# The first steps of an SSD stage: TensorE's projections held back, the split of x and the diagonals moved, output weights loaded later

## The edit

On TensorE the first B/C projection waits until dt has its bias, the second until the Ln is done, the third until ScalarE has read the banks of the first two; x of pair 0 waits until group 0's bank is read, and the sums are turned ahead of x of pair 0. The copy that makes `x.hi` moves from the head of ScalarE's stage to its step 1, and the subtraction that makes `x.lo` from the head of GpSimd's to its step 2. GpSimd's first two diagonals (`spread_d`) move behind the first two `take_off`. SyncE loads the first three output weights, and x of pair 2, behind the first loads of the sums.

```diff
--- before.py
+++ after.py
@@ -1527,16 +1527,17 @@
             for i in range(RING_IN):
                 for which in range(2):
                     load_in(i, which)
-            for i in range(RING_OUT):
-                load_out(i)
-            load_in(RING_IN, 0)
             sp.wait_ge(copied, 1)
             for b in range(1, NBATCH):
                 sp.dma_start(cum_dram[b].rearrange("t c (n h) -> (c n) t h", h=HB),
                              acum[:, :, b * HB:(b + 1) * HB]).then_inc(cum_stored, 16)
             sp.wait_ge(cum_stored, 16 * (NBATCH - 1))
             load_sums(1)
+            load_in(RING_IN, 0)
+            load_out(0)
             load_sums(2)
+            for i in range(1, RING_OUT):
+                load_out(i)
             for i in range(RING_IN, NPAIR + 1):
 
                 load_in(i, 1)
@@ -1570,9 +1571,13 @@
                 return mm
 
             def project_bc(r):
-                if r == BATCH_ROUNDS:
+                if r == 0:
                     pe.wait_ge(dt_biased, 1)
-                elif r > BATCH_ROUNDS:
+                elif r == 1:
+                    pe.wait_ge(log_done, 1)
+                elif r == BATCH_ROUNDS:
+                    pe.wait_ge(bc_tap0, 2 * BATCH_ROUNDS)
+                else:
                     pe.wait_ge(score_read, r)
                 project(bc_bank(r), lambda f, c: k.w_bc[:, f * SG + r, c, :]).then_inc(bc_mm, 1)
 
@@ -1657,13 +1662,15 @@
                 if i < NPAIR:
                     if i >= 2:
                         pe.wait_ge(conv, i - 1)
+                    elif i == 0:
+                        pe.wait_ge(bc_tap0, 2)
                     project_step(i, 0, X0 + i % 2).then_inc(x_mm, 1)
 
             def step(i, exists):
+                if i == 0:
+                    turn_sums()
                 if not is_early(i):
                     project_x(i)
-                if i == 0:
-                    turn_sums()
                 for r in at(i, 2 * STEPS):
                     project_bc(r)
                 if exists(1):
@@ -1776,13 +1783,14 @@
                     make_w_hi(i + 1, 1)
                 if is_early(i + 1):
                     x_tap(i + 1)
+                if i == 1:
+                    act.activation(whole(x.hi), whole(x.feat), ACT.Copy).then_inc(x_hi_made, 1)
                 if i % SB == (2 if i < SB else 1) and (i // SB + 1) * BATCH_ROUNDS < NQ:
                     exponentials((i // SB + 1) * BATCH_ROUNDS, BATCH_ROUNDS)
                 for r in at(i, 2 * STEPS):
                     bc_silu(r)
 
             k.wait(act)
-            act.activation(whole(x.hi), whole(x.feat), ACT.Copy).then_inc(x_hi_made, 1)
             link(act.activation(neg_a[:, :], k.head[:, 1:2], ACT.Exp))
             act.wait_ge(dt_mm, 1)
             act.activation(dt_f[:, :], psum[0:SH, BC, 0:TOK], ACT.Identity, bias=k.head[:, 0:1]).then_inc(dt_biased, 1)
@@ -1847,6 +1855,9 @@
             def step(i, exists):
                 for r in at(i, STEPS):
                     combine(r)
+                if i == BATCH_ROUNDS:
+                    pool.wait_ge(x_hi_made, 1)
+                    pool.tensor_tensor(whole(x.lo), whole(x.feat), whole(x.hi), ALU.subtract).then_inc(x_lo_made, 1)
                 if is_split(i + 1):
                     make_w_lo(pool, i + 1, 0)
                 if exists(2) and i - 2 < NPAIR - 1:
@@ -1860,17 +1871,15 @@
                         take_off(r)
 
             pool.memset(sq_sum[:, :, :], 0.0).then_inc(sq_added, 1)
-            pool.wait_ge(x_hi_made, 1)
-            pool.tensor_tensor(whole(x.lo), whole(x.feat), whole(x.hi), ALU.subtract).then_inc(x_lo_made, 1)
             k.first.wait(pool)
-            for c in range(QUAD // 2):
-                spread_d(c)
             pool.wait_ge(copied, 1)
             for r in range(BATCH_ROUNDS):
                 pool.tensor_tensor(cum_eye[:, r], heads(acum, r), k.eye_c[:, :].unsqueeze(1).unsqueeze(1).broadcast_to(CW),
                                    ALU.mult).then_inc(eye_made, 1)
             for r in range(BATCH_ROUNDS):
                 take_off(r)
+            for c in range(QUAD // 2):
+                spread_d(c)
             pool.wait_ge(copied, 3)
             for r in range(BATCH_ROUNDS):
                 scores_dt(r)
```

## What the kernel has to compute

```python
proj = input_states @ in_proj_w.T
gate, h_BC, dt = proj[..., :INTER], proj[..., INTER:INTER + CONV_DIM], proj[..., INTER + CONV_DIM:]
h_BC = silu(causal_conv(h_BC, conv_w, K=4) + conv_b)
hidden, Bx, Cx = ...                        # 64 heads x 64, 8 groups x 128 twice
dt2 = softplus(dt + dt_bias);  A = -exp(A_log)
A_cum = cumsum(A * dt2) within chunks of 32 tokens
M = (C_c . B_c) * exp(segsum(A_c))          # 32x32 per chunk and head
Yd = M @ (hid * dt2)
state = (B_c * exp(A_cum[-1] - A_cum)).T @ (hid * dt2)
Yoff = (C_c @ state) * exp(A_cum)           # the same chunk's state: no carry between chunks
y = Yd + Yoff + hid * D
yg = y * silu(gate)
return (norm_w * yg * rsqrt(mean(yg * yg) + EPS)) @ out_proj_w.T
```

## Baseline

| | |
|---|---|
| median of three runs | 424.98 us (424.89 to 425.13) |
| the profiled execution | 426.12 us |
| its span, slowest core | 424.4 us (the cores lie from 421.3 to 424.4 us) |
| granted TensorE clock, by core | 0.856 to 0.863 |
| busy, share of the span | TensorE 89%, VectorE 67%, ScalarE 57%, GpSimd 42% |
| VectorE's convolutions over x (L1892, 96 instructions) | 38.8 us busy |
| TensorE's x and z projections from unsplit weights (L1556, 96 instructions) | 28.3 us busy |

### Profiler output for the unedited kernel

The page is one execution under the profiler, slowest core; times in us unless marked ns, Lnnn a source line. Parts: engine busy times, 40 slices in busy tenths (PEclk is TensorE's granted clock), DMA queues, the critical chain, the costliest instruction groups (busy, mean ns, idle before and its releaser), DMA issues. The chain is left out here.

```text
span 424.4 us, 6859 instructions; the slowest of 8 cores (421.3 to 424.4 us)
## 1 busy us (share of the span) xinstructions
PE 377.8 (89%) x2324; PEld 292.5 (69%) x2324; DVE 286.3 (67%) x770; ACT 241.9 (57%) x548; POOL 177.6 (42%) x152
## 2 busy tenths in 40 slices
PE   5957987899799489799999999999999879999993
PEld 4542332388687377577888988998888578987672
DVE  1479999977866637999786698655366895434313
ACT  2598776504200147956669678776626688982221
POOL 0049989816100033594967677564202523000000
PEclk9885999999855588788888888888879999999998
DMA  6498500009900035511644733642007960000000
GB/s 129 157 284 252 175 0 1 0 4 247 334 36 4 0 79 145 129 61 64 123 100 125 175 76 101 148 103 70 6 1 205 268 141 3 0 2 2 0 1 14
DMA packets 27880, 39.93 MB, mean 94 GB/s; under 512 B 16076, under 2 KB 17900, under 8 KB 26733
## 3 DMA queue, kind: packets, MB, share of 16 engines
q1 hardware_dynamic: 27845, 39.49, 34.3%
HBM read 37.70 MB, written 0.21 MB: 89 GB/s over the span
## 5 line engine op out<-in xcount | busy, mean ns | idle before, releaser
L1892 DVE SCALAR_TENSOR_TENSOR s_acc<-psum,s_conv,s_acc 128x255 f32<-128x255 f32 (+2 forms) x96 | 38.8, 474 | 18.5 <-ACT s_acc L1708 18.5
L409 POOL TENSOR_TENSOR m_drive<-m_dtu,m_b_all 128x1024 f32<-128x1024 f32 x15 | 36.2, 2418 | 25.0 <-DVE m_dtu L662 25.0
L535 PE MATMUL psum<-m_read,ident 128*128 128x512 f32 x64 | 34.9, 674 | 11.0 <-DVE m_read L686 11.0
L1638 PE MATMUL psum<-s_ring_out,s_yg 128*128 128x256 f32 x128 | 37.2, 444 | 1.0 <-DVE s_yg L1947 1.0
L675 DVE TENSOR_TENSOR_SCAN m_state<-psum,m_drive 128x1024 f32<-128x1024 f32 x16 | 36.5, 2281 | 0.6 <-ACT psum L601 0.6
L601 ACT ACTIVATE psum<-m_dt,m_a 128x255 f32<-128x255 f32 x64 | 26.6, 463 | 10.2 <-DVE m_state L675 10.2
L1638 PEld LDWEIGHTS psum<-s_ring_out,s_yg 128*128 128x128 f32 x128 | 27.5, 224 | 5.9 <-issue 1.7
L535 PEld LDWEIGHTS psum<-m_read,ident 128*128 128x128 f32 x64 | 11.9, 206 | 26.6 <-DVE m_read L686 16.3
L1556 PE MATMUL psum<-x_feat,s_ring_in 128*128 128x256 f32 x96 | 28.3, 449 | 0.0
L1708 ACT ACTIVATE s_acc<-psum,s_conv 128x256 f32<-128x256 f32 x32 | 16.3, 559 | 19.4 <-PE psum L167 12.5
L1845 POOL TENSOR_TENSOR s_sq_sum<-s_sq_sum,s_sq 128x512 f32<-128x512 f32 x15 | 20.8, 1386 | 9.7 <-ACT s_sq L1762 9.5
(11 more groups left out here) (389 smaller groups left out, 1083.3 us busy)
## 6 DMA issues: line engine op xcount, KB each, us to landing
s_ring_in<-in_s_w_in SPq DMA_DIRECT2D x32, 256.0 KB, 3.7
x_w_gu<-in_x_w_gu SPq DMA_DIRECT2D x1, 4224.0 KB
s_ring_out<-in_s_w_out SPq DMA_DIRECT2D x16, 256.0 KB, 4.0
x_w_dn<-in_x_w_dn SPq DMA_DIRECT2D x1, 2112.0 KB
f_d_w<-in_f_d_w SPq DMA_DIRECT2D x2, 1024.0 KB, 12.6
m_b_all<-m_bc_dram SPq DMA_DIRECT2D x4, 512.0 KB, 6.0
s_w_bc<-in_s_w_bc SPq DMA_DIRECT2D x1, 2048.0 KB, 12.1
a_w_q<-in_a_w_q SPq DMA_DIRECT2D x1, 2048.0 KB, 17.6
```

What stands on the lines that cost most here:

```text
L409: return eng.tensor_tensor(drive[:, n % SLOTS, :, :], dtu[:, :, :], b_all[:, n, :].unsqueeze(1).broadcast_to([P, MC, TOK]), ALU.mult)
L535: mm = pe.matmul(psum[:, Y + h, :], sh.ident[:, :], read[:, n % 2, part, :].rearrange("p m n -> p (m n)"), start=False, stop=n == MS - 1, ...
L1638: mm = pe.matmul(bank(OUT)[:, t, :], yg[:, i % 2, f, t * P:(t + 1) * P], w_out[:, i % RING_OUT, f, :], start=i == 0 and t == 0 and f == 0, ...
L1892: ins = v.scalar_tensor_tensor(out=dst[:, f, back:SEQ], in0=bank(b)[:, f, 0:SEQ - back], scalar=k.conv[:, row, SK - 1 - back:SK - back], i ...
```

## Forecast, written ahead of the run

VectorE was taken to set the pace in the SSD stage's first 50 us, fed by TensorE. 425.0 + 1.7 (later first segments) - 0.6 (fuller clock) = 426.1 us, within 423.8 to 427.4.

## On the chip

Run time went down by 1.3%.

The kernel after takes 420.35 us (median of four executions), the kernel before 424.94 us: a ratio of 0.987 (95% interval 0.984 to 0.990), 1.3% faster.

The account below looks back on a forecast made before the run.

Parts of the forecast that it names:

- what the clock gives back: TensorE's first projections: two pauses may keep the full clock over three, 1.2 us; half counted, 0.6; at most 2.6.
- The later onset: Start of the SSD stage: the second B/C projection waits for the Ln, so the first segments come about 1.7 us later.
- what the turn of the sums gives back: TensorE, ahead of the x projection: turning the sums earlier takes away only a short wait.
- The moved work: x split, diagonals, output weights: they use idle time, given nothing; the 0.63 us copy's removal brings Ln's end to 159.60.
- TensorE's idle time ahead of the first turned pair: TensorE in the onset: its idle time of 3.03 us shrinks to about 2.
- the stretch near half clock behind it: TensorE behind that idle time: the stretch at 0.58 may go, counted at nothing.
- this stretch lies beside VectorE's chain: Onset: VectorE sets the pace, so losing TensorE's slow stretch at 0.58 is counted at nothing.

Follow-up runs that it names:

- the holds alone: The kernel before with only the new waits on TensorE's first B/C and x projections, nothing else moved: 420.5 us, ratio 1.006 (1.003 to 1.008).

## Review

### Why the prediction was wrong

**The main cause of the gain is the granted clock of TensorE in the SSD stage.** On a chip that lowers it, the kernel before fell from 1.00 to 0.81 within 4.6 to 7.4 us of the stage's first matmul and, but for a stretch at 0.50 behind TensorE's wait of 3 us, stayed there until about 310 us; the kernel after did not fall. Side by side on one such chip that was 425.21 against 418.98 us. On another chip, where the kernel before read 1.00 for most of the stage as well, it took 418.75 us and the kernel after 419.93: the same change, 0.3% slower. Two traces of the kernel before price the level by itself: the stage takes 159.1 us at 0.81 and 150.4 at 1.00, 8.7 us apart. They come from two chips, but the kernel after, which keeps the level on both, takes 153.0 and 153.4 us there, and on the chip that lowers it the two cores that stayed up in an execution of the kernel before were 8.2 us shorter than the other six (414.1 against 422.3 us, the mean of three executions). At one clock the change costs 2.6 of these 8.7 us (153.0 against 150.4), which leaves a gain of 6.1; the measured stage is 5.8 us shorter (153.5 against 159.3). The prediction said 426.1 us and slower; 420.35 was measured.

**The step that failed: what the clock gives back.** The prediction saw in the rows that the first projections ran at the full clock (1.86 us) and the later one at the lower (2.27 us), and saw that two pauses might keep the full clock longer. It let them save 0.6 us, and 2.6 us at most. The size was wrong by a factor of ten and more, because the level was taken for a matter of the next few microseconds. The page before showed otherwise: its clock line read 8, or 7, from the stage's start to its end, and the trace had the step down in the stage's first microseconds. The question to ask was what 0.81 costs over 150 us in which TensorE is busy for 89.5 of every 90 us. An upper bound from the page would have been 0.19 of about 155 us, nearly 30 us; the measured 8.7 us are less, and part of the reason is that at the higher clock TensorE waits for GpSimd and VectorE in 7 of every 90 us and has stretches at half clock.

**The later onset: right, a little too large.** The prediction let the second B/C projection wait for ScalarE's Ln, the last step of the softplus, and so put the first segments 1.7 us later at an unchanged clock. With both kernels at 1.00 they came 1.07 us later (13.46 against 12.39 us into the stage). That projection started where it was expected, on the Ln. What was sized too small is what the turn of the sums gives back when it stands ahead of the x projection: the prediction took it for a short wait and let 0.1 us of its 1.8 go, but the turn cost TensorE 1.41 us in its old place and 0.55 in the new one. With the turn moved and the holds left out, x started at 7.11 us all the same, and with the holds alone at 7.14, so either of them delays it as much as both. In the measured pair the two effects met: at 0.81 the old order reached its segments at 13.37 us, at 1.00 the new one reached them at 13.45.

**The moved work: the copy right, the subtraction wrong.** The prediction took the 0.63 us copy out of ScalarE's chain, and with all moves outside TensorE and nothing else the segments did start 0.66 us sooner. It gave the moved work no cost in its new places. In step 2 of the pipeline, where GpSimd has no gap, the 1.27 us subtraction delayed what stands behind it by 1.21 us. With these moves alone the time of the slowest core did not change (418.4 against 418.75 us), though the stage was 1.3 us longer in the mean of the cores.

**TensorE's idle time ahead of the first turned pair was to shrink from 3.03 to about 2 us; it grew to 3.40**, and the stretch near half clock behind it stayed (0.65 in place of 0.58 of the full clock). The step that this stretch lies beside VectorE's chain was right: in the kernel before with that wait filled by matmuls the stretch went, and the first chunk products started within 0.02 us of where they had.

**What is shown and what is not.** That the level explains the gain is shown by the two traces of the kernel before, by the two chips and by the pairs of cores that stayed up. That the change keeps the level up is shown by the executions side by side on the chip that lowers it. That it is the two pauses among TensorE's first projections (0.96 and 0.63 us) is a likely reading, since the fall came while TensorE had been busy without a gap from the stage's first matmul, and since filling them on the other chip brought four of eight cores to 0.81 for 4 us. It is not shown: on that other chip the kernel before has no such pause either and kept 1.00, and on the chip that matters it was not isolated: less work on the other engines and the DMA queues in the same microseconds (on core 6 the DMA share was 0.01 between 161 and 162 us, though 0.76 in the microsecond ahead of it, and 0.63 and 0.86 where the level fell before) remains a rival. Why one chip holds the level for 150 us and the other lets it go after a few is open too.

The Trainium skill, on the page "TensorE: Matmul & The Clock Gate", in the section "Seeing it yourself", tells of a peak-current limiter that takes a die to 13/16 of the clock, 1.95 GHz, under dense matmuls on several of its cores, and holds it while the load lasts. The level agrees with the 0.81 read here. By that rule the kernel after should have been lowered as well, for its load behind the onset is the same; on the chip that lowers the kernel before, its traces read 0.81 nowhere, and on the other chip neither kernel was lowered in this stage. Nor did the level last as long as the load: with the pauses filled, core 0 read 0.81 from 209 to 213.5 us and 1.00 from 200 to 208 and from 215 to 222, with TensorE busy for 4.5 of 4.5, 8 of 8 and 5.9 of 7 us. Nor was it always the whole die: in one execution of the kernel before cores 2 and 3 read 0.91 and 0.92 while the other six read 0.85 to 0.86.

### What to carry to other kernels

Read the clock's line of the page before the chain. Where it stands between its usual levels through a whole stage that fills TensorE, price that level over the stage first, find the microsecond in which it fell, and ask whether the change touches what TensorE does there; a change that makes the onset slower can then still win. And time both kernels side by side on more than one chip: this change is 1.4% faster on one and 0.3% slower on another.

Work moved out of an onset is only free where the queue that takes it has a gap: 1.27 us on a GpSimd queue without one came out as 1.2 us.

### What the runs showed of the hardware

- The same kernel was granted 0.91 over its span (418.75 us) on one chip and 0.86 (425.21 us) on another, in nearly every execution on each.
- The step from 1.00 to 0.81 came by pairs of cores (0 and 1, 2 and 3, and so on), not by core or by die. In the kernel before it lay at 157.4 us on core 0 and 157.2 on core 1, whose stages start at 151.87 and 152.56, and at 160.2 and 160.0 us on cores 6 and 7, whose stages start at 154.98 and 154.97. In all four traces that have the step in the onset the two cores of a pair lie 0.2 us apart, each counted from the start of its own span, even where their stages start 1.7 us apart.
- On the chip where the kernel before kept 1.00 in the SSD stage it did read 0.81 in the stage behind it, on every core, from about 317 us on, and for 7 to 16 us; then it came back to 1.00. On the chip that lowers it, the kernel after read 0.81 nowhere.
- On the chip that holds it, the lower level outlasted TensorE's wait of 3 us in the stage: behind it the clock stood near 0.5 for a few microseconds and then came back to 0.81, not to 1.00.
- At the higher clock TensorE no longer fills the SSD stage: it is busy for 83.17 of 90 us and waits 3.6 us for GpSimd and 3.3 us for VectorE.
